# Final sums of a MoE layer: loads, adds and stores in pairs of tiles, issued from two queues instead of in groups of four tiles from one

**Trace summary.** The page is one execution under the profiler, slowest core; times in us unless marked ns, Lnnn a source line. Parts: engine busy times, 40 slices in busy tenths (PEclk is TensorE's granted clock), DMA queues, the critical chain, the costliest instruction groups (busy, mean ns, idle before and its releaser), DMA issues.

```text
span 311.7 us, 4783 instructions
## 1 busy us (share of the span) xinstructions
PE 246.1 (79%) x1396; PEld 179.4 (58%) x1396; DVE 200.0 (64%) x613; ACT 111.2 (36%) x245; POOL 178.7 (57%) x224
## 2 busy tenths in 40 slices
PE   8548799898897889789997885899989979777500
PEld 3416588776676767569886533567555655444300
DVE  2636676699999998753566559667657646364505
ACT  1042471646755723212106165243433314332000
POOL 1514962669669677322217035677777777777730
PEclk9875695999999999999999679899999999999955
DMA  7996000000000000000000024122222111222177
GB/s 234 369 387 251 2 0 0 4 0 0 0 3 0 2 0 0 2 1 2 0 2 0 0 61 80 35 60 49 55 51 54 51 53 52 53 52 51 51 203 209
DMA packets 17287, 19.32 MB, mean 62 GB/s; under 512 B 2704, under 2 KB 14608, under 8 KB 17008
## 3 DMA queue, kind: packets, MB, share of 16 engines
q1 hardware_dynamic: 14048, 12.90, 13.0%
q0 software_dynamic: 2496, 5.16, 6.6%
q10 hardware_dynamic: 720, 0.98, 0.9%
HBM read 14.36 MB, written 4.67 MB: 61 GB/s over the span
## 4 chain that ended last, share of the span: by engine, by line
PE 38%; DVE 24%; POOL 14%; DMA 10%; issue 8%; ACT 2%; SPq 2%; DVEq 0%; POOLq 0%; ACTq 0%
PE bank L893 6%; PE bank L911 4%; DMA WM<-z_rows,GI 4%; POOL RS L1401 4%; DVE P L1023 4%; DVE P L1014 3%; PE bank L827 3%; PE bank L549 3%; PE bank L572 3%; PE bank L810 2%; DMA X<-x_in_dram 2%; DMA y_rows<-W,DI 2%; DMA W1s<-y_rows 2%; POOL WM L1517 2%; DVE P L1293 2%
## 5 line engine op out<-in xcount | busy, mean ns | idle before, releaser
L1517 POOL DMA_INDIRECT WM<-z_rows,GI x39 | 37.9, 971 | 15.9 <-issue 7.6
L1525 POOL DMA_INDIRECT y_rows<-W,DI x39 | 38.4, 986 | 12.3 <-issue 9.1
L893 PE MATMUL bank<-WGU,W 128*128 x78 | 40.0, 595 | 0.0
L1347 DVE TENSOR_SCALAR W<-bank,WROW 128x128 f32<-128x128 f32 x39 | 13.7, 351 | 31.0 <-PE bank L911 22.3
L501 ACT ACTIVATE W<-bank 128x256 f32<-128x256 f32 x39 | 15.0, 384 | 42.9 <-PE bank L893 42.9
L950 DVE TENSOR_SCALAR Z<-X,MV,RS 128x128 f32<-128x128 f32 x54 | 23.3, 478 | 7.7 <-POOL RS L1401 7.2
L911 PE MATMUL bank<-WD1g,A 128*128 x156 | 26.3, 291 | 2.4 <-DVE A L1340 2.3
L911 PEld LDWEIGHTS bank<-WD1g,A 128*128 128x128 f32 x156 | 20.4, 190 | 10.7 <-issue 9.7
L600 PE MATMUL bank<-H2T,WGU 128*128 128x256 f32 x96 | 23.6, 380 | 0.0
L1398 POOL TENSOR_SCALAR VE<-MV 128x2 f32<-128x2 f32 (+1 forms) x24 | 5.6, 234 | 31.0 <-DVE MV L1037 21.6
L885 PEld LDWEIGHTS bank<-CF,WM 128*128 128x128 f32 x39 | 5.4, 140 | 30.9 <-DMA WM<-z_rows,GI 25.5
(11 more groups left out here) (215 smaller groups left out, 579.5 us busy)
## 6 DMA issues: line engine op xcount, KB each, us to landing
WGU<-wgu_dram SPq DMA_DIRECT2D x1, 2048.0 KB, 10.4
W1s<-y_rows SPq DMA_DIRECT2D x6, 256.0 KB, 5.3
z_rows<-Z SPq DMA_DIRECT2D x4, 260.0 KB, 5.0
X<-x_in_dram SPq DMA_DIRECT2D x4, 256.0 KB, 7.1
WD<-wd_dram SPq DMA_DIRECT2D x1, 1024.0 KB, 12.2
out_dram<-X SPq DMA_DIRECT2D x4, 256.0 KB, 2.5
WM<-wmod_dram ACTq DMA_DIRECT2D x2, 384.0 KB, 5.2
WM<-z_rows,GI POOLq DMA_INDIRECT x39, 2.6
```

Of the source, the lines that this page charges most:

```text
L893: mm(B[2 + j % 2][:, :], XT[j % 3], w[:, bass.ds(e * (2 * FE), 2 * FE)], start=True, stop=True)\
L1517: G.indirect_dma_start(GX[j % GATHERS], None, z_dram.ap(), bass.IndirectOffsetOnAxis(GI[:, j:j + 1].bitcast(U32), 0))\
L1525: G.indirect_dma_start(y_dram.ap(), bass.IndirectOffsetOnAxis(DI[:, j:j + 1].bitcast(U32), 0), YX[j % SCATTERS], None).then_inc(S(f"scatte ...
```

**Starting point.**

| what | value |
|---|---|
| time, median of 3 runs | 314.92 us (313.41 to 315.06) |
| span of the profiled execution | 311.7 us |
| end of the last scatter's landing, as the chain has it | 297.2 us |
| eight loads issued by SyncE, first and last start | 297.3 to 301.2 us |
| GpSimd's two adds | 301.3 to 303.9 us |
| VectorE's six adds | 304.0 to 308.7 us |
| four stores issued, first and last start | 305.4 to 308.8 us |

**Computes.**

```python
def _L1_ffn_ref(hidden_states, router_w, w_gate, w_up, w_down, sw_gate, sw_up, sw_down, gate_w):
    x = hidden_states.reshape(-1, d)
    probs = softmax(x @ router_w.T, axis=-1)            # 8 experts
    rw, sel = top_k(probs, 2)                           # two experts a token
    cw = zeros((T, 8)).at[arange(T)[:, None], sel].set(rw)
    ...                                                 # h = silu(x @ w_gate[e]) * (x @ w_up[e]); y = h @ w_down[e]
    moe_out = einsum('te,etd->td', cw, y)               # = row of 1st choice + row of 2nd choice
    return moe_out + sigmoid(x @ gate_w.T) * shared
...
x = x + gb * _L1_ffn_ref(h, ...)                        # out = x4 + row k=0 + row k=1, token by token
```

**Patch.** The eight groups of sums are now pairs of tiles. The k=0 rows of all eight pairs are loaded by SyncE and the k=1 rows by ScalarE's queue, in transfers of 128 KB (16 loads for 8), in the order of the pairs. VectorE adds pairs 0, 2, 3, 5, 6 and 7, GpSimd pairs 1 and 4. Each pair is stored by itself, in transfers of 128 KB: VectorE's six by SyncE, GpSimd's two by ScalarE. The pairs' loads take over the semaphores of the first loads of X under a common name, so pairs 0 to 3 wait for 48 in place of 32.

```diff
--- before.py
+++ after.py
@@ -237,13 +237,20 @@
         Z4A = [sum(NORMA[:g + 1]) for g in range(4)]
         Z4D = [sum(NORMD[:g + 1]) for g in range(4)]
 
+        yv = y_dram.ap()[0:2 * TOKENS, :].rearrange("(k t p) d -> p k t d", p=128, k=2)
+        POOL_SUMS = (1, 4)
+        DVE_SUMS = tuple(n for n in range(PAIRS) if n not in POOL_SUMS)
+
+        def yb_pair(n, k):
+            return YB[n // 2][:, k, 2 * (n % 2):2 * (n % 2) + 2, :]
+
         @blk.sync
         def _(sp):
-            sp.dma_start(X[:, 0:4, :], xv[:, 0:4, :]).then_inc(S("x_in0"), 16)
+            sp.dma_start(X[:, 0:4, :], xv[:, 0:4, :]).then_inc(S("rows_in0"), 16)
             sp.dma_start(CF[:, :], const_f).then_inc(s_cf, 16)
             sp.dma_start(WQKV0[:, :], wqkv0).then_inc(s_w0, 16)
             for g in range(1, 4):
-                sp.dma_start(X[:, 4 * g:4 * g + 4, :], xv[:, 4 * g:4 * g + 4, :]).then_inc(S(f"x_in{g}"), 16)
+                sp.dma_start(X[:, 4 * g:4 * g + 4, :], xv[:, 4 * g:4 * g + 4, :]).then_inc(S(f"rows_in{g}"), 16)
             sp.dma_start(WGU0i[:, :], wgu0).then_inc(s_wi, 16)
             for w, src in enumerate((wq1, wk1, wv1)):
                 sp.dma_start(W1[:, w, :], src).then_inc(s_w1, 16)
@@ -268,17 +275,13 @@
 
             for b in range(SCATTERS):
                 sp.wait_ge(S(f"scattered{b}"), 16 * len(range(b, SLOTS, SCATTERS)))
-            yv = y_dram.ap()[0:2 * TOKENS, :].rearrange("(k t p) d -> p k t d", p=128, k=2)
-            for g in (3, 0, 1, 2):
-                for k in range(2):
-                    sp.dma_start(YB[g][:, k, :, :], yv[:, k, 4 * g:4 * g + 4, :]).then_inc(S(f"y_in{g}"), 16)
-            for g in (0, 1, 3, 2):
-                if g < 3:
-                    sp.wait_ge(S("x5"), 2 * g + 2)
-                else:
-                    sp.wait_ge(S("x5p"), 2)
-                sp.dma_start(outv[:, 4 * g:4 * g + 4, :], X[:, 4 * g:4 * g + 4, :]).then_inc(S("out"), 16)
-            sp.wait_ge(S("out"), 64)
+            for n in range(PAIRS):
+                sp.dma_start(yb_pair(n, 0), yv[:, 0, 2 * n:2 * n + 2, :]).then_inc(S(f"rows_in{n}"), 16)
+            for n in range(PAIRS):
+                if n not in POOL_SUMS:
+                    sp.wait_ge(S("x5"), 2 * (DVE_SUMS.index(n) + 1))
+                    sp.dma_start(outv[:, 2 * n:2 * n + 2, :], X[:, 2 * n:2 * n + 2, :]).then_inc(S("out"), 16)
+            sp.wait_ge(S("out"), 16 * PAIRS)
 
         def lead(i):
 
@@ -507,6 +510,14 @@
                     expert_x(j + 3)
                 if j in SHARED_AT and SHARED_AT[j][0] == "gu":
                     shared_silu(SHARED_AT[j][1])
+
+            for b in range(SCATTERS):
+                act.wait_ge(S(f"scattered{b}"), 16 * len(range(b, SLOTS, SCATTERS)))
+            for n in range(PAIRS):
+                act.dma_start(yb_pair(n, 1), yv[:, 1, 2 * n:2 * n + 2, :]).then_inc(S(f"rows_in{n}"), 16)
+            for i, n in enumerate(POOL_SUMS):
+                act.wait_ge(S("x5p"), 2 * (i + 1))
+                act.dma_start(outv[:, 2 * n:2 * n + 2, :], X[:, 2 * n:2 * n + 2, :]).then_inc(S("out"), 16)
 
 
         @blk.tensor
@@ -968,7 +979,7 @@
 
 
             for g in range(4):
-                dve.wait_ge(S(f"x_in{g}"), 16)
+                dve.wait_ge(S(f"rows_in{g}"), 16)
                 bn(range(4 * g, 4 * g + 4))
                 for t in range(4 * g, 4 * g + 4):
                     V.bn_aggr(MV[:, 0, t, :], ST[:, t, :]).then_inc(S("mv"), 1)
@@ -1377,12 +1388,12 @@
                         shared_x4(n)
 
 
-            for g in range(3):
-                dve.wait_ge(S(f"y_in{g}"), 32)
+            for i, n in enumerate(DVE_SUMS):
+                dve.wait_ge(S(f"rows_in{n}"), 48 if n < 4 else 32)
                 for k in range(2):
                     if k == 1:
-                        dve.wait_ge(S("x5"), 2 * g + 1)
-                    V.tensor_tensor(X[:, 4 * g:4 * g + 4, :], YB[g][:, k, :, :], X[:, 4 * g:4 * g + 4, :], ALU.add)\
+                        dve.wait_ge(S("x5"), 2 * i + 1)
+                    V.tensor_tensor(X[:, 2 * n:2 * n + 2, :], yb_pair(n, k), X[:, 2 * n:2 * n + 2, :], ALU.add)\
                         .then_inc(S("x5"), 1)
 
 
@@ -1543,11 +1554,13 @@
                 if j >= GATHERS - 1:
                     scatter(j - GATHERS + 1)
             pool.wait_ge(S("x4"), T)
-            pool.wait_ge(S("y_in3"), 32)
-            for k in range(2):
-                if k == 1:
-                    pool.wait_ge(S("x5p"), 1)
-                G.tensor_tensor(X[:, 12:16, :], YB[3][:, k, :, :], X[:, 12:16, :], ALU.add).then_inc(S("x5p"), 1)
+            for i, n in enumerate(POOL_SUMS):
+                pool.wait_ge(S(f"rows_in{n}"), 48 if n < 4 else 32)
+                for k in range(2):
+                    if k == 1:
+                        pool.wait_ge(S("x5p"), 2 * i + 1)
+                    G.tensor_tensor(X[:, 2 * n:2 * n + 2, :], yb_pair(n, k), X[:, 2 * n:2 * n + 2, :], ALU.add)\
+                        .then_inc(S("x5p"), 1)
 
 
 def laid_out(i):
```

**Effect.** Slower: a run takes 0.62% more time than it did.

Over 21 runs each the changed kernel took 316.55 us in the median against 314.79 us before; the ratio is 1.0062, with a 95% interval of 1.0038 to 1.0086. The profiled execution took 315.14 us, with a span of 313.2 us (before: 311.7 us).

The account below looks back on a forecast made before the run. The prediction took DMA loads, landing near 307.3 us, then a tail of adds and stores, as the bound. Savings of 0.7 us and 0.4 us, together 1.1 us, gave 313.8 us, most likely 312.5 to 315.1 us.

Parts of the forecast that it names:

- GpSimd's adds end well before VectorE's last pair and cost nothing: Final sums: GpSimd's half-sized adds, about 0.63 us each, were to end well before VectorE's last pair and add no time.
- Gain on the last adds, 0.7 us: Tail after the last load: VectorE's last two adds, with half the elements, were to take about 0.35 us each, not 0.69.
- Gain on the last store, 0.4 us: End of the tail: the last store, 128 KB with less queued ahead, was to land 0.4 us sooner.
- Early stores against late loads, the feared loss of up to 3 us: Final loads: early stores, 0.9 MB, might delay the last pair by up to 3 us, giving 316.6 us; slower had chance 0.07.
- Twice as many issues, hidden by the loads: Final stage: twice as many issues, some 0.4 us each, split between two queues, were to be hidden by the loads.

**Why the prediction was wrong.**

The prediction said 313.8 us, 1.1 us less than the 314.92 us it had been given: 0.7 us saved on VectorE's last adds and 0.4 us on the last store, with GpSimd's adds free because they end well before VectorE's. The kernel took 316.55 us against 314.79 us, ratio 1.0062 (1.0038 to 1.0086).

**The main cause: the end of the program waits for GpSimd's closing drain, and the change made GpSimd's last add 2.6 us later.** The drain is one of the closing instructions, which end an engine's part of the program. In every trace GpSimd's drain ends 6.4 to 6.5 us after GpSimd's last operation, whatever that is (us from the span's start; SyncE takes its branch when the last store has landed; the last column is the part of the span that the change touches, free of shifts further up):

| kernel | GpSimd's last operation ends | its drain ends | last store landed (SyncE's branch) | span | span less first load's issue |
|---|---|---|---|---|---|
| before | 303.9 | 310.4 | 311.4 | 311.7 | 14.4 |
| after | 306.5 | 312.9 | 310.7 | 313.2 | 15.7 |
| after, GpSimd sums pairs 0 and 1 | 303.6 | 310.1 | 310.7 | 311.1 | 13.6 |
| before, useless operation added late on GpSimd | 308.8 | 315.3 | 312.8 | 315.5 | 17.1 |
| before, k=1 loads moved to ScalarE's queue | 305.7 | 312.2 | 312.9 | 313.2 | 14.9 |
| after, all sums on VectorE | 296.4 | 302.8 | 311.0 | 311.4 | 13.6 |

Every span is the later of the drain's end and the last store's landing, plus 0.2 to 0.4 us. Before, GpSimd summed the group that was loaded first and its drain was hidden with 1.0 us to spare. After, it sums pair 4, whose loads landed at 304.97 us. Two runs show it as the cause: with only GpSimd's pairs moved forward the changed kernel took 313.0 us, ratio 0.9987 (0.9945 to 1.0029) to before, and with only a useless 0.10 us operation added late on GpSimd the old kernel took 316.36 us, ratio 1.0079 (1.005 to 1.0108). Two queues and 24 small transfers are not the cause: the first of these runs has them and shows no loss, the second has neither and loses.

Point by point:

- **"GpSimd's adds end well before VectorE's last pair and cost nothing": this step failed.** They did end 2.3 us before VectorE's last add (306.5 against 308.8 us), but GpSimd is done only when its drain is, 6.4 us after its last add, and that was left out of the sum. The chain of waits could not show this: closing instructions count as no work, and the chain ended with VectorE. The row was there before the change, a drain of 7767 ns on GpSimd that ended only 1.0 us ahead of the last store's landing.
- **Gain on the last adds, 0.7 us: not there.** A half-sized add took 0.42 us, not half of 0.69, so two would save 0.5 us. Even that went, because VectorE was no longer waiting for the last load: it added from 305.91 to 308.83 us without a pause, and ended 0.1 us later than before. One of these adds ran beside an add of GpSimd and took 0.86 us in place of 0.42 (see the last section); without that VectorE would have ended near 308.4 us, an estimate. So GpSimd's adds weren't free for VectorE either, though the drain hid it.
- **Gain on the last store, 0.4 us: there, and about double.** The last store, of 128 KB, landed 1.8 us after its issue; before, the last store, of 256 KB, took 2.6 us. (The prediction took 2.3 us for it, which was the quickest of the four stores, and so had it land near 311.0 instead of 311.4 us.) With VectorE 0.1 us later, the stores were done at 310.7 us instead of 311.4. That 0.7 us is the real gain of the change in the traces; with the drain out of the way it shows, 13.6 us from the first load to the end against 14.4 us.
- **Early stores against late loads, the feared loss of up to 3 us: not seen.** The last pair's k=1 load, issued at 301.1 us, landed 6.3 us later, near 307.4 us, against 307.29 us for the last load before. That this feared case came to 316.6 us, almost the measured time, is chance: its mechanism took no part.
- **Twice as many issues, hidden by the loads: right.** The last load was issued at 301.1 us, before at 301.2 us.
- **Sum.** Stores 0.7 us earlier, drain 2.5 us later than before and 2.2 us behind the stores; 0.2 us of the span's 1.5 us had arisen before the first load was issued. The medians lie 1.76 us apart; the traces are of single executions and account for 1.5 us.

Open: whether the changed kernel with GpSimd's sums moved to the first pairs, or dropped, is faster than the old one. Their profiles are 0.8 us shorter from the first load on, but the intervals of both ratios reach 1 (0.9945 to 1.0029 and 0.9931 to 1.0005).

**What to carry to other kernels.**

This kernel ended when the last engine had finished its closing instructions, not when the last byte had landed: look up the drain of each engine before moving work to GpSimd near the end. Here GpSimd's last operation had to end about 6.5 us before the last store landed. So GpSimd could take the first two pairs of the final stage without moving the end, and pair 4 of eight was already too late. Every kernel measured here gathers and scatters on GpSimd; whether its drain is as long in one that doesn't isn't tested. When a trace has a stretch at the end without work or traffic, suspect that the chain of waits stops too early, and read the rows of queue instructions.

**What the runs showed of the hardware.**

- GpSimd's drain at the end of the program ended 6.4 to 6.5 us after its last operation in all six traces, whether that was an indirect transfer, an add or a memset of 0.10 us. In the trace after, the closing drains of ScalarE, VectorE and SyncE took 0.15, 0.46 and 0.007 us. What GpSimd does in that time isn't shown.
- VectorE's add of two on-chip tiles was held up while GpSimd added. In the trace after, one VectorE add begins inside a GpSimd add and takes 0.86 us, where its like take 0.42 (the timeline; the second row holds it and the add after it):

```profile
305.77 0.72 POOL L1562 TENSOR_TENSOR X<-W1s,X 128x256 f32<-128x256 f32 x1
...
305.91 1.32 DVE L1396 TENSOR_TENSOR X<-W1s,X 128x256 f32<-128x256 f32 x2 [0.91 <-DMA W1s<-y_rows]
```

  With only the k=1 loads moved to the second queue, a VectorE add of 128x512 begun at 304.76 us beside a GpSimd add (304.43 to 305.68 us) took 1.48 us instead of 0.69. With GpSimd's sums moved to pairs 0 and 1, one begun at 303.23 us beside a GpSimd add (302.89 to 303.61 us) took 0.66 us instead of 0.42. With no sums on GpSimd none of VectorE's 16 adds took over 0.43 us. The Trainium skill, page "SBUF — State Buffer", section "SBUF: two separate sides", says that a VectorE operation with two SBUF inputs and a GpSimd operation that reads SBUF take one port pair in turn, the later one fully blocked. The traces agree: each slow add began second and ended only after GpSimd's, at 306.77 against 306.49 us, at 306.24 against 305.68 us and at 303.89 against 303.61 us. What was left of it then, 0.28, 0.56 and 0.28 us, is about what its columns cost by themselves: by the 0.27 us that halving the width saves, an estimate, 256 columns take 0.27 us and 512 take 0.54 us. So VectorE seems to have moved hardly any data until GpSimd was done.
- Halving an add saved less than half: 0.69 to 0.42 us on VectorE (128x512 to 128x256), 1.26 to 0.72 us on GpSimd.
